# Batch 1's token selection placed at half steps 2 to 5 instead of 0 to 5 in a fused attention and FFN layer

### What does this kernel compute?

```python
imp = (gelu(x @ W1 + b1) @ W2 + b2)[..., 0]
_, idx = top_k(imp, 64); idx = sort(idx)
k, v = split(take(x, idx) @ Wkv)              # 4 heads of 16
q = rope(x @ Wq, all positions)               # 16 heads of 16
k = rope(k, idx)
scores = q @ k.T * SCALE, masked where idx > query position
attn = softmax(scores) * sigmoid(imp[idx])
x = layernorm(x + (attn @ v) @ Wo)
h = silu((x @ gate_w.T) * gate_s) * ((x @ up_w.T) * up_s)
out = layernorm(x + (h @ down_w.T) * down_s)
```

### What was edited?

The compares of batch 1 move from half steps 0 and 1 to 2 and 3, the counts from 2 to 3, rank and indicators from 2 to 4 (directly behind the shifts), the selection from the end of half step 3 to the middle of 5, keys and mask from 4 to 5, and the key blocks stay in 5. The gate of batch 1 moves from 6 to 7 and its exponential on ScalarE from 4 to 5, as both are placed by `KEYS_AT`.

```diff
-        KEYS_AT = 4
+        COUNTS_AT, PICK_AT, KEYS_AT = 3, 4, 5
@@ VectorE, prepare(step)
                     topk_own(1)
-                    topk_ahead(1, 0)
-                    topk_ahead(1, 1)
-                elif step == 1:
-                    topk_ahead(1, 2)
-                    topk_ahead(1, 3)
                 elif step == 2:
-                    topk_pick(1)
+                    for c in range(NT - 1):
+                        topk_ahead(1, c)
+                elif step == 3:
+                    topk_ahead(1, NT - 1)
                 elif step == KEYS_AT:
                     keys(1)
                     mask(1)
-                elif step == KEYS_AT + 1:
                     key_blocks(1)
                 elif step == KEYS_AT + 2:
                     gates(1)
@@ VectorE, behind the shifts
+                if step == PICK_AT:
+                    topk_pick(1)
                 g = tile_at(step, NORM_LAG)
@@ TensorE
                     probs_T(k)
+                if step == KEYS_AT:
+                    select(1)
                 g = tile_at(step, SCORES_AT)
                 if g is not None and g > 0:
                     scores(g)
-                if step == KEYS_AT + 1:
+                if step == KEYS_AT:
                     key_mm(1)
...
-                if step == 2:
+                if step == COUNTS_AT:
                     for c in range(NT):
                         count_mm(1, c)
...
-                if step == KEYS_AT - 1:
-                    select(1)
```

### Where does the old version spend its time?

The page is one execution under the profiler, slowest core; times in us unless marked ns, Lnnn a source line. Parts: engine busy times, 40 slices in busy tenths (PEclk is TensorE's granted clock), DMA queues, the critical chain, the costliest instruction groups (busy, mean ns, idle before and its releaser), DMA issues.

```text
span 115.1 us, 2116 instructions
## 1 busy us (share of the span) xinstructions
PE 103.3 (90%) x681; PEld 83.5 (73%) x681; DVE 78.8 (69%) x195; ACT 66.6 (58%) x143; POOL 61.0 (53%) x99
## 2 busy tenths in 40 slices
PE   5979998988559999999999998999999999999920
PEld 2338764667448969797979797978887787899910
DVE  0098886499977069996978894627365477279882
ACT  5017313897073075756687769572745844686870
POOL 1000029999019928288747465052788623789840
PEclk9999999999975599999999999999999999999999
DMA  2999933600000000000000000000000000000244
GB/s 72 285 376 401 405 129 88 282 0 3 0 0 0 0 6 0 3 3 6 0 0 0 0 0 0 6 0 0 0 0 6 0 3 0 0 6 3 91 137 137
DMA packets 3643, 7.04 MB, mean 61 GB/s; under 512 B 1328, under 2 KB 2608, under 8 KB 3376
## 3 DMA queue, kind: packets, MB, share of 16 engines
q1 hardware_dynamic: 3488, 6.76, 16.5%
q10 hardware_dynamic: 144, 0.14, 0.6%
HBM read 5.85 MB, written 1.05 MB: 60 GB/s over the span
## 4 chain that ended last, share of the span: by engine, by line
PE 73%; DVE 13%; issue 5%; POOL 4%; ACT 3%; POOLq 0%; DVEq 0%; ACTq 0%
PE bank L990 12%; PE bank L1011 6%; PE front L963 5%; PE middle L1031 4%; PE front L1031 4%; PE bank L1042 4%; PE front L1042 4%; PE middle L1042 4%; PE middle L974 4%; PE bank L1090 4%; PE bank L1031 4%; PE bank L912 4%; PE bank L934 3%; PE bank L902 3%; DVE nmax L732 2%
## 5 line engine op out<-in xcount | busy, mean ns | idle before, releaser
L990 PEld LDWEIGHTS bank<-vblk,prT 128*128 128x128 f32 x128 | 16.6, 202 | 3.2 <-ACT prT L535 1.8
L990 PE MATMUL bank<-vblk,prT 128*128 128x34 f32 x128 | 17.4, 283 | 0.5 <-ACT prT L535 0.4
L357 POOL TENSOR_TENSOR wqkv<-qraw,table 128x256 f32<-128x256 f32 x8 | 5.6, 697 | 20.9 <-DVE xT_lo L698 15.8
L732 DVE TENSOR_REDUCE nmax<-front 128x16 f32<-128x1024 f32 x8 | 9.8, 1220 | 4.4 <-PE front L963 4.3
L392 POOL TENSOR_TENSOR hid_lo<-sh,hid_hi 128x512 fp32r<-128x512 f32 x7 | 9.0, 1291 | 6.7 <-ACT hid_hi L475 6.7
L535 ACT ACTIVATE prT<-middle 128x512 f32<-128x512 f32 x16 | 9.5, 593 | 4.6 <-PE middle L974 4.6
L549 ACT ACTIVATE pr<-sh 128x512 f32<-128x512 f32 x16 | 10.0, 626 | 3.3 <-DVE sh L739 3.3
L739 DVE TENSOR_TENSOR sh<-front,nmax 128x512 f32<-128x512 f32 x16 | 10.3, 686 | 0.3
L974 PE MATMUL middle<-const,pr 128*128 128x128 f32 x64 | 10.1, 283 | 0.0
L963 PE MATMUL front<-kblk,qT 64*128 64x256 f32 x64 | 9.1, 408 | 0.2 <-ACT qT L454 0.2
L367 POOL TENSOR_SCALAR ve<-mv 128x1 f32<-128x1 f32 x8 | 1.5, 190 | 14.1 <-DVE mv L767 13.8
(11 more groups left out here) (140 smaller groups left out, 271.2 us busy)
## 6 DMA issues: line engine op xcount, KB each, us to landing
ffn_mem<-gu_dram SPq DMA_DIRECT2D x1, 1408.0 KB, 8.6
xT_mem<-xT_dram SPq DMA_DIRECT2D x2, 512.0 KB, 6.3
xT_mem<-x_dram SPq DMA_DIRECT2D x1, 1024.0 KB, 4.8
out_dram<-ffn_mem SPq DMA_DIRECT2D x8, 128.0 KB, 1.7
ffn_mem<-dw_dram SPq DMA_DIRECT2D x1, 768.0 KB, 9.7
const<-const_dram SPq DMA_DIRECT2D x1, 451.5 KB, 6.4
wqkv<-wqkv_dram SPq DMA_DIRECT2D x1, 384.0 KB, 5.7
wo<-wo_dram SPq DMA_DIRECT2D x1, 256.0 KB, 7.7
```

What stands on the lines that cost most here:

```text
L732: v.tensor_reduce(nmax[:, g % 2, :, :], front[:, :, :].rearrange("p i (h r) -> p i h r", r=KS), AX.X, ALU.max, negate=True).then_inc(s_nma ...
L990: last = mm(pv_bank[:, at:at + 2 * (HD + 1)], prT[:, k % 3, j, :], vblk[:, g // NT, kv, :, :], start=True, stop=True)
```

### How long did it take before?

| what | value |
|---|---|
| three timed runs | 116.74, 118.72, 119.4 us |
| profiled execution, its own time | 116.86 us |
| span of that execution in the trace | 115.1 us |
| TensorE busy (matmul) | 103.3 us, 90% |
| VectorE busy | 78.8 us, 69% |
| ScalarE busy | 66.6 us, 58% |
| GpSimd busy | 61.0 us, 53% |
| chain that ended last | TensorE 73%, VectorE 13%, issue 5%, GpSimd 4%, ScalarE 3% |

### What was predicted before the run?

Around the change VectorE and TensorE were taken to alternate, with TensorE starved and then at half clock, and the stretch after to be TensorE's. Keys 3.0 us earlier, less 0.5 us: 118.7 - 2.5 = 116.2 us, range 113.8 to 118.8.

### Did it help?

The edit saved 3.0% of the run time.

The changed kernel took 113.4 us (median of four runs, 113.32 to 114.1) against 117.93 us before (four runs, 116.74 to 119.4): ratio 0.9698, 95% interval 0.9639 to 0.9756. The ratios and intervals in this document compare fast runs alone: some executions fall into a slower state (118.72 and 119.4 us of the kernel before), and these count only in the medians. The profiled execution took 113.32 us with a span of 111.5 us, 3.6 us less than the 115.1 us before.

A forecast was written before the change was run, and what follows sets the result against it.

The forecast's parts named there:

- The half clock: TensorE, short of work, runs at 1.2 GHz at 36 to 38 us; a steadier stream cuts the 2.51 us selection by 1.25 us.
- The likeliest case: TensorE's clock holds through the selection, keys start 3.0 us earlier, kernel takes 116.2 us; chance 0.50 of over 2% faster.
- its less likely form: The counts' sparse matmuls, near 31.6 to 34.2 us, still bring the half clock; gain only about 0.5 us, 118.2 us.
- the size of the compares: On VectorE, batch 1's compares keep their 4.75 us behind tile 1's reduction and shifts; indicators done near 37.7 us.
- The path behind the selection: The stretch after the selection is TensorE's and moves as a whole, giving 118.7 - 2.5 = 116.2 us.
- this load: GpSimd's rotations wait for the indicators, from 33.96 to about 37.8 us, delaying low halves and first norm; 0.5 us off.
- The sum: Whole kernel: keys 3.0 us earlier, less 0.5 us for GpSimd, taken from 118.7 us, gives 116.2 us.
- The strongest way to slower: Half clock later and some 4 us longer, GpSimd holding the first norm: two microseconds lost, about 121 us; slower chance 0.12.

### Why was the prediction right in its direction and too small?

The main cause of the gain is that TensorE's clock no longer falls, together with compares of batch 1's tokens on VectorE that are 1.7 us shorter (3.02 us instead of 4.75 us) because GpSimd is quiet beside them. In the old order the fallen clock had cost 3.3 us: from tile 2's scores to the start of the keys it was 8.65 us, and 5.37 us with useless matmuls that kept the clock up. The new half steps were not needed for either. The prediction named the clock and missed the compares.

- **The half clock** was read rightly. The prediction said that TensorE, short of work, fell to the 1.2 GHz level (0.50 at 36 to 38 us), and that a steadier stream would keep it up. After the change it is 1.00 there, and the selection takes 1.34 us instead of 2.51 us. Two runs bear out the cause. The old order with useless matmuls in TensorE's idle time kept 1.00 and was faster (115.73 us, ratio 0.9846, interval 0.9702 to 0.999), though these matmuls put tile 2's scores off by 1.1 us. The changed kernel with TensorE made to wait 3.33 us ahead of the same scores fell to 0.50 and took 118.16 us instead of 113.4 us, a loss of 4.8 us, which is more than the wait itself. The Trainium skill, TensorE: Matmul & The Clock Gate, Part 1, states the same two levels and that a throttled clock is released by activity; the trace agrees on both levels. The likeliest case was therefore the right one to take, and its less likely form (half clock still there, 118.2 us) did not come.
- **The step that failed is the size of the compares**: "the 4.75 us of compares now follow them". Moved, they took 3.02 us. So the indicators were done at 35.8 us and not 37.7 us, and the keys started 4.96 us earlier and not 3.0 us. The 4.75 us had been measured while GpSimd finished one tile's rotation and did another's beside them, until 28.8 us; the 128x384 compare took 0.91 us there and 0.41 us in the new place. With the rotations put back beside the moved compares, they took 6.03 us, the clock fell again behind TensorE's waits for them, and the kernel took 116.89 us, ratio 0.9975 to the kernel before (interval 0.9938 to 1.0012): the whole gain was gone. The Trainium skill, SBUF — State Buffer, Who interferes with whom, states that a VectorE instruction in a two-port mode and a GpSimd instruction lock each other out of a shared port pair. The trace agrees in that the same instruction takes twice as long beside GpSimd; whether the compares run in such a mode, and which port it is, no run here shows.
- **The path behind the selection** failed too: "The stretch after it is TensorE's and moves as a whole". In the changed kernel the chain that ended last runs from the indicators through GpSimd's rotations, low halves and first norm, 35.86 to 48.40 us, and TensorE waits 0.65 us for that norm. The prediction named this load and took 0.5 us off for it. GpSimd's rotations began 1.9 us later and not 3.8 us, and still the gain went from 4.96 us at the keys to 3.61 us at the norm's transpose, so 1.35 us were lost. The 1.7 us by which the compares are shorter lie on this chain in full: by an estimate from these rows, compares of 4.75 us in the new place would have left 3.6 - 1.7 = 1.9 us.
- **The sum** put the gain at 2.5 us; the two profiled executions differ by 116.86 - 113.32 = 3.54 us. Two misses, 2.0 us too little at the keys and 0.85 us too little lost behind them, partly cancel in it. The larger part of the miss in time is the base: the sum starts from 118.7 us, the median of runs of 116.74, 118.72 and 119.4 us, while the execution from whose rows the 2.5 us were worked out took 116.86 us. Of the 2.88 us between 116.2 us and 113.32 us, 1.84 us are this base and 1.04 us the gain. The range down to 113.8 us ended 0.4 us above the measured 113.4 us. The strongest way to slower (half clock later and longer, two microseconds lost) did not occur in the changed kernel; where TensorE was made to wait it did, and that kernel took 1.0085 of the time before (interval 1.0045 to 1.0124), about 1 us more.
- **What the new order itself is worth**: with the old half steps, GpSimd's fifth rotation held back, and seven small useless matmuls in TensorE's idle time, the kernel took 112.42 us, against 113.36 us for the changed kernel on the same chip. The change worked because it brought the compares into GpSimd's quiet time and gave TensorE other work meanwhile; both can be had without it, 0.9 us faster. In the old order the profiled execution went from 116.86 to 113.81 us with GpSimd quiet alone, and to 112.31 us with the useless matmuls as well. How the 3.54 us of the changed kernel divide between clock and compares is open, as shorter compares alone also shortened the spell at half clock.

### What carries over to other kernels?

A duration read from a row holds only beside the neighbours that it was measured with: before a piece of work is moved, see what the other engines do beside it now and what they will do in its new place. Where TensorE's granted clock falls, look at what starved it just before; keeping it fed, even with useless matmuls in time that is idle anyway, can pay: with GpSimd quiet it brought the profiled execution from 113.81 to 112.31 us. And a start that an engine off the chain waits for (here GpSimd's, for the indicators) may become the new chain once the old one is shorter. A forecast that is worked out from the rows of one execution is best taken off the time of that execution.

### Unexpected about the hardware

- No long pause was needed for the clock to fall. In the kernel before the longest single wait of TensorE ahead of the fall was 1.48 us, in the new order with GpSimd rotating beside the compares 1.40 us; in each case there were several waits in a row with only short matmuls between them. In the old order with GpSimd quiet, two waits of 0.40 and 1.48 us stood ahead of the fall.
- The fall did not come with the idle time but after it: with GpSimd rotating beside the moved compares, TensorE was busy 0.26 us of 32 to 34 us and 0.79 us of 34 to 36 us at 1.00, and full from 36 us on at 0.54 and 0.50. The price was paid by the work behind the gap. In the changed kernel with TensorE made to wait 3.33 us, it had fallen shortly before the wait ended (0.50 at 32.25 to 32.50 us, first matmul at 32.60 us).
- A useless float32 128x256 matmul, put in to keep TensorE busy, took 0.46 us at full clock and shows as two records (five of them: 2.32 us, x10), so a count of records is not a count of instructions.
